# First and last pass of a two-layer kernel: four image rows of one channel in each partition

### What does this kernel compute?

```python
x = x + conv_mish(group_norm(x), kernel)       # layer 0: depthwise 7x7, then y * tanh(softplus(y))
x = x + glcm_gate(group_norm(x), W1, W2)       # layer 1

def group_norm(v, G=32):                       # one group = 2 channels of 256 x 256 pixels
    g = v.reshape(B, G, C // G, H, W)
    m = g.mean((2, 3, 4), keepdims=True); s = g.var((2, 3, 4), keepdims=True)
    return ((g - m) / sqrt(s + 1e-5)).reshape(v.shape)

def glcm_gate(x, W1, W2):
    # histogram of pairs of 8 grey levels in 4 directions -> 16 features per channel
    ...
    return x * (w + 1.0)[:, :, None, None]     # one gate per image and channel
```

### What was edited?

In the first and the last pass the 512 KB of a group are laid out so that partitions 0 to 63 hold four image rows each of the group's first channel and partitions 64 to 127 four rows each of its second: 128 pieces of 4 KB. bn_stats in the first pass still takes 512 elements of each of 128 partitions at a time; a group of the normalization is the two channels together. In the last pass ScalarE now works on partitions 0 to 63 and VectorE on partitions 64 to 127, with 1024 elements in each. `phase_conv` and `phase_pairs` are as before.

```diff
--- before.py
+++ after.py
@@ -159,10 +159,12 @@
     HALVES = IMAGES // HALF
     assert ROW == 2 and W == 256 and GROUPS <= 512 and N_ANG * LOWS == P
 
-    x_g = x.rearrange("b (g c) (p r) w -> (b g) p c (r w)", c=2, r=ROW)
-    out_g = out.rearrange("b (g c) (p r) w -> (b g) p c (r w)", c=2, r=ROW)
+    HALF_P = P // 2
+    x_g = x.rearrange("b (g c) (q r) w -> (b g) (c q) (r w)", c=2, q=HALF_P)
+    out_g = out.rearrange("b (g c) (q r) w -> (b g) (c q) (r w)", c=2, q=HALF_P)
     x1_dram = nc.dram_tensor("x1_dram", (GROUPS, 2, H, W), F32, kind="Internal").ap()
     x1_g = x1_dram.rearrange("g c (p r) w -> g p c (r w)", r=ROW)
+    x1_out = x1_dram.rearrange("g c (q r) w -> g (c q) (r w)", q=HALF_P)
     const = shape_constants()
     const_dram = {n: nc.inline_tensor(a, name=f"const_{n}").ap() for n, a in const.items()}
 
@@ -287,11 +289,12 @@
                 @block.sync
                 def _(sp):
                     for k in range(BUFS):
-                        sp.dma_start(xb[:, k], x_g[k]).then_inc(x_in[k], 16)
+                        sp.dma_start(xb[:, k].rearrange("p c n -> p (c n)"), x_g[k]).then_inc(x_in[k], 16)
                     with sp.Fori(1, GROUPS // BUFS) as i:
                         for k in range(BUFS):
                             sp.wait_ge(x_used, BUFS * (i - 1) + k + 1)
-                            sp.dma_start(xb[:, k], x_g[bass.ds(BUFS * i + k, 1)].rearrange("o p c n -> (o p) c n")
+                            sp.dma_start(xb[:, k].rearrange("p c n -> p (c n)"),
+                                         x_g[bass.ds(BUFS * i + k, 1)].rearrange("o p n -> (o p) n")
                                          ).then_inc(x_in[k], 16)
 
                 @block.vector
@@ -1141,8 +1144,8 @@
         def phase_out():
             with ExitStack() as local:
                 BUFS = 4
-                xb = local.enter_context(nc.sbuf_tensor("out_x", [P, BUFS, 2, PX], F32))
-                yb = local.enter_context(nc.sbuf_tensor("out_y", [P, BUFS, 2, PX], F32))
+                xb = local.enter_context(nc.sbuf_tensor("out_x", [P, BUFS, 2 * PX], F32))
+                yb = local.enter_context(nc.sbuf_tensor("out_y", [P, BUFS, 2 * PX], F32))
                 x_in = [local.enter_context(nc.semaphore(f"out_x_in{k}")) for k in range(BUFS)]
                 stored = [local.enter_context(nc.semaphore(f"out_stored{k}")) for k in range(BUFS)]
                 act_done = local.enter_context(nc.semaphore("out_act_done"))
@@ -1152,21 +1155,21 @@
                 @block.sync
                 def _(sp):
                     for k in range(BUFS):
-                        sp.dma_start(xb[:, k], x1_g[k]).then_inc(x_in[k], 16)
+                        sp.dma_start(xb[:, k], x1_out[k]).then_inc(x_in[k], 16)
                         sp.sem_inc(stored[k], 16)
 
                     def store(i, k):
                         g = BUFS * i + k
                         sp.wait_ge(act_done, g + 1)
                         sp.wait_ge(dve_done, g + 1)
-                        sp.dma_start(out_g[bass.ds(g, 1)].rearrange("o p c n -> (o p) c n"), yb[:, k]
+                        sp.dma_start(out_g[bass.ds(g, 1)].rearrange("o p n -> (o p) n"), yb[:, k]
                                      ).then_inc(stored[k], 16)
 
                     with sp.Fori(0, GROUPS // BUFS - 1) as i:
                         for k in range(BUFS):
                             store(i, k)
-                            sp.dma_start(xb[:, k], x1_g[bass.ds(BUFS * i + BUFS + k, 1)
-                                                           ].rearrange("o p c n -> (o p) c n")
+                            sp.dma_start(xb[:, k], x1_out[bass.ds(BUFS * i + BUFS + k, 1)
+                                                             ].rearrange("o p n -> (o p) n")
                                          ).then_inc(x_in[k], 16)
                     for k in range(BUFS):
                         store(GROUPS // BUFS - 1, k)
@@ -1180,8 +1183,9 @@
                             t = 2 * (BUFS * i + k)
                             act.wait_ge(x_in[k], 16 * i + 16)
                             act.wait_ge(stored[k], 16 * i + 16)
-                            nc.scalar.activation(yb[:, k, 0, :], xb[:, k, 0, :], ACT.Identity,
-                                                 bias=out_shift[:, bass.ds(t, 1)], scale=out_scale[:, bass.ds(t, 1)]
+                            nc.scalar.activation(yb[0:HALF_P, k], xb[0:HALF_P, k], ACT.Identity,
+                                                 bias=out_shift[0:HALF_P, bass.ds(t, 1)],
+                                                 scale=out_scale[0:HALF_P, bass.ds(t, 1)]
                                                  ).then_inc(act_done, 1)
 
                 @block.vector
@@ -1191,8 +1195,8 @@
                             t = 2 * (BUFS * i + k) + 1
                             dve.wait_ge(x_in[k], 16 * i + 16)
                             dve.wait_ge(stored[k], 16 * i + 16)
-                            nc.vector.tensor_scalar(yb[:, k, 1, :], xb[:, k, 1, :], out_scale[:, bass.ds(t, 1)],
-                                                    out_shift[:, bass.ds(t, 1)], ALU.mult, ALU.add
+                            nc.vector.tensor_scalar(yb[HALF_P:P, k], xb[HALF_P:P, k], out_scale[HALF_P:P, bass.ds(t, 1)],
+                                                    out_shift[HALF_P:P, bass.ds(t, 1)], ALU.mult, ALU.add
                                                     ).then_inc(dve_done, 1)
 
         window_offsets = sb("window_offsets", [P, 2 * SIDE_WINDOWS + 1])
```

### What does the profiler show before the change?

One profiled execution on the slowest core, in us unless ns is written; L12 is line 12 of the kernel. 1 busy time (PEld: TensorE's weight loads), 2 busy tenths in 40 slices (PEclk: granted clock), 3 DMA queues, 4 the chain that ended last, 5 costly groups with the idle time before them and its releaser, 6 DMA issues. The chain is left out here.

```text
span 27186.9 us, 1209686 instructions
## 1 busy us (share of the span) xinstructions
PE 23560.0 (87%) x543866; PEld 21518.4 (79%) x543866; DVE 19823.8 (73%) x31392; ACT 18761.2 (69%) x20488; POOL 3.4 (0%) x6
## 2 busy tenths in 40 slices
PE   0677777789999999999999999999999999999900
PEld 0333333369999999999999999999999999999900
DVE  9999999986666766666666666666666766667622
ACT  0666666667777777777777777777777777777633
POOL 0000000000000000000000000000000000000000
PEclk9999999999999999999999999999999999999955
DMA  9444444410000000000000000000000000000099
GB/s 383 109 109 108 109 109 108 109 52 20 20 21 20 21 20 20 21 20 21 20 20 21 20 20 20 20 21 20 20 21 20 21 20 20 21 20 21 17 385 405
DMA packets 1283266, 1749.51 MB, mean 64 GB/s; under 512 B 99888, under 2 KB 754608, under 8 KB 1278896
## 3 DMA queue, kind: packets, MB, share of 16 engines
q1 hardware_dynamic: 1278896, 1678.02, 19.1%
HBM read 1074.17 MB, written 536.87 MB: 59 GB/s over the span
## 5 line engine op out<-in xcount | busy, mean ns | idle before, releaser
L756 PE MATMUL banks<-block_code,low_code 128*128 128x80 fp8e4 x524288 | 18998.1, 202 | 324.2 <-issue 288.0
L756 PEld LDWEIGHTS banks<-block_code,low_code 128*128 128x128 fp8e4 x524288 | 18883.2, 100 | 389.4 <-issue 389.4
L722 ACT ACTIVATE block_code<-comb,plus 128x1024 f32<-128x1024 uint8 x10240 | 10866.3, 1137 | 5011.8 <-PE banks L756 5009.9
L876 DVE TENSOR_SCALAR low_code<-comb 128x1024 f32<-128x1024 uint8 x16384 | 10049.5, 689 | 2560.8 <-PE banks L756 2560.8
L510 PE MATMUL banks<-turned,band 128*128 128x512 f32 (+1 forms) x9216 | 3803.2, 571 | 1168.3 <-DVE turned L526 1168.0
L510 PEld LDWEIGHTS banks<-turned,band 128*128 128x128 f32 x9216 | 1838.7, 204 | 3134.0 <-issue 2076.4
L850 DVE TENSOR_TENSOR comb<-centre,near 128x1024 int16<-128x1024 int16 x2048 | 1420.9, 694 | 3267.9 <-ACT unseen L727 3263.3
L727 ACT ACTIVATE unseen<-comb,limit 128x1024 bf16<-128x1024 uint8 x2048 | 2320.2, 1133 | 0.0
L472 ACT ACTIVATE newton<-newton,one 128x1040 f32<-128x1040 f32 x512 | 594.9, 1162 | 1367.4 <-DVE newton L548 1367.4
L710 ACT ACTIVATE unseen_range<-pair_x,limit 128x1024 bf16<-128x1024 f32 x1024 | 1167.8, 1141 | 70.3
L1183 ACT ACTIVATE out_y<-out_x,out_shift,out_scale 128x512 f32<-128x512 f32 x512 | 416.6, 814 | 915.2 <-DMA out_x<-x_dram 915.2
(11 more groups left out here) (104 smaller groups left out, 8778.9 us busy)
## 6 DMA issues: line engine op xcount, KB each, us to landing
stat_x<-in_x_dram SPq DMA_DIRECT2D x512, 512.0 KB, 9.2
conv_x<-in_x_dram SPq DMA_DIRECT2D x2048, 128.0 KB, 2.9
x_dram<-x SPq DMA_DIRECT2D x2048, 128.0 KB, 2.3
pair_x<-x_dram SPq DMA_DIRECT2D x512, 512.0 KB, 3.3
out_x<-x_dram SPq DMA_DIRECT2D x512, 512.0 KB, 8.6
out_dram<-out_y SPq DMA_DIRECT2D x512, 512.0 KB, 7.9
near<-near SPq DMA_DIRECT2D x512, 127.0 KB
by_col<-const_by_col SPq DMA_DIRECT2D x1, 112.0 KB, 2.1
```

Of the source, the lines that this page charges most:

```text
L722: ins = nc.scalar.activation(block_code[:, a % 2, :, m, :], high, ACT.Identity, bias=plus[:, m:m + 1], scale=float(by))
L756: ins = nc.tensor.matmul(ps[2 * (a % 2) + c][:, 0:BLOCK_COLS], low_bytes[:, a % 2, c * QUADS + i, :], block_bytes[:, a % 2, c * QUADS + i, :],
L876: ins = nc.vector.tensor_scalar(low_code[:, a % 2, :, m, :], comb_bytes(a % 2, 0), float(by), float(add), ALU.mult, ALU.add)
```

### What were the times without the change?

| | |
|---|---|
| median of 3 runs | 27189.79 us (27186.19 to 27192.89) |
| profiled execution | 27188.64 us, its span 27186.9 us |
| busy, share of the span | PE 87%, DVE 73%, ACT 69%, POOL 0% |
| first pass | from the start to about 703 us |
| last pass | about the last 1,320 us |
| DMA, first slice of 40 | 9 tenths, 383 GB/s |
| DMA, last two slices of 40 | 9 tenths, 385 and 405 GB/s |

### What happened to the run time?

The kernel needs nearly the same time, 0.27% less.

The changed kernel takes 27116.31 us (median, 27112.50 to 27125.69), the kernel before, run beside it, 27187.43 us (27185.91 to 27197.16). The ratio is 0.9973, 95% interval [0.9964, 0.9983]: faster by 71 us, 0.27%.

What follows compares the result with a forecast made beforehand. The prediction took VectorE to bound the first pass and the DMA engines the last; -40 (fewer pieces) - 3 (first pass) + 0.4 (longer instructions), about -42 us, gave 27149 us, range 27112 to 27190.

Steps and rivals of the forecast that it cites:

- faster by over 0.2%: Whole kernel: the outcome that the time falls by more than 0.2%, given a chance of 0.32.
- within 0.2%: Whole kernel: the outcome that the time stays within 0.2% of the kernel before, given a chance of 0.62.
- The first pass is bounded by VectorE, the gain there is at most 9.5 us: First pass: VectorE busy 598.03 of 630 us sets the pace; larger pieces return at most 9.5 us, 3 us counted.
- The DMA engines bound the last pass, and half of the pieces is worth 3% of it, 40 us: Last pass: DMA share 1.05, some 1,320 us; halving the pieces gains 0 to 6%, taken as 3%, 40 us.
- the page's 30 us: Last pass: about 3 cycles of overhead per packet, by the Trainium skill, would alone give about 2.3%, 30 us.
- The longer instructions cost about 0.4 us once: Last pass: ScalarE from 814 to about 1141 ns, VectorE 546 to about 1,090, side by side; 0.4 us at the end.
- The strongest way to a slower time, the cycle of four buffers: Last pass: if the 8.6 us landing stays, ScalarE's extra 0.3 us per cycle costs 38 us, 27228 us; slower: chance 0.06.

### Why the time fell inside the range, and where the prediction's steps failed

The forecast was 27149 us, 41 us less than the 27190 before (its terms add up to 42.6 us less). Measured were 27116 us, 71 us less than the kernel before beside it, inside the stated range of 27112 to 27190 and 4 us from its lower end. That it lies inside is in part luck: the range was made for the last pass alone, as 0 to 79 us of gain there, and that pass gave 31.5 us; more than half of the gain came from the first pass, where 3 us were counted. The gain is 0.27%, with an interval of 0.17% to 0.36%; the prediction gave "faster by over 0.2%" a chance of 0.32 and "within 0.2%" one of 0.62, so what was measured is the one it held less likely.

**The main cause.** Both passes were paced by the DMA engines, and they move a 512 KB group faster in 128 pieces of 4 KB than in 256 of 2 KB. The first pass got 38.6 us shorter (387 to 410 GB/s), the last 31.5 us (408 to 417), and all between them 0.4 us. With the pieces put back to 2 KB at the new addresses the kernel took 27170.6 us, so 54 of the 71 us are the pieces' size: 22.9 us in the first pass and 30.2 in the last (1322.9 against 1292.7 us). The other 16 us belong to the first pass and to where its 2 KB pieces landed: with 64 bytes behind each buffer and nothing else changed, the old kernel's first pass ended at 685.4 us in place of 702.5. With 4 KB pieces, padding behind the buffers gave nothing: the loads stayed at 410 GB/s. What in the memory or the engines makes this cost isn't known.

**"The first pass is bounded by VectorE, the gain there is at most 9.5 us" was wrong.** It gained 38.6 us. VectorE was listed as busy 598.03 of 630 us, and only 9.5 of its 44.5 us of idle time were put down to the load, so the rest was taken for something of VectorE's own. With half of the elements in each bn_stats (418 ns and not 685) that pass still ended at 702.1 us: it was bounded by the loads. Two readings of the profile before point to it. The DMA share of this stretch was 1.05, the same as in the last pass, which the prediction rightly called saturated. And the bn_stats follow each other unevenly. These are the ones between 100 and 600 us, before and after the change:

```profile
L303 DVE BATCH_NORM_STATS2 moments<-stat_x 128x512 f32 x739 | 475.4, 685 | 25.4
```

```profile
L306 DVE BATCH_NORM_STATS2 moments<-stat_x 128x512 f32 x783 | 501.2, 685 | 0.0
```

One is listed with 685 ns, yet the second of a group starts 610 ns after the first, as the records overlap. In the same 500 us 739 of them are 677 ns each and 783 are 639 ns each, so from one group to the next it was some 743 ns before and 667 ns after: a wait for the load in every group, in both kernels. Before, half of it stood in the profile as idle time, without a releaser (35.0 us over 512 groups are 68 ns for each); after, none of it did, and VectorE looks fully busy. It still isn't the bound: with its work halved in the kernel after, the pass ended at 663.9 us as well.

**"The DMA engines bound the last pass, and half of the pieces is worth 3% of it, 40 us" had the right mechanism and a size that was a quarter too large.** Measured were 31.5 us, 2.4% of 1324.2. Of these 30.2 us are the pieces: over 512 groups with 16 pieces fewer on each of the 16 engines (256 fewer in a load and its store, if they are shared out evenly), 3.7 ns for a piece. In the first pass 22.9 us over 512 groups and 8 pieces fewer are 5.6 ns for a piece. Why a piece costs more where there are loads alone stays open.

The Trainium skill, "DMA: Bandwidth & Descriptors", section "Why small descriptors are slow (HBM only)", states about 3 cycles of fixed overhead for each packet, from which the prediction worked out 30 us for the last pass, beside its sum. The measured 30.2 us agree with it. One fixed cost for a packet doesn't fit both passes, with 3.7 ns in the last and 5.6 ns in the first. The prediction would have been nearer in that term with the page's 30 us, and no nearer in the other, since it had the wrong bound there.

**"The longer instructions cost about 0.4 us once" is less than the runs can resolve, and both durations were misjudged.** ScalarE's operation went from 814 to 1240 ns, where 1141 was forecast from an activation that writes bf16; the activation of 128x1024 that writes f32 takes 1227 ns in the kernel before (pair_x, line 700). VectorE's went from 546 to 816 ns, not to 1090: the second 512 elements cost 270 ns. Neither matters beside 2.50 us for a group. **The strongest way to a slower time, the cycle of four buffers, did not come.** The loads' landing shrank from 8.6 to 8.0 us while the operations got longer, and with eight buffers in place of four the last pass took 1292.7 us again.

### What carries over to other kernels?

Before an engine that is 95% or even 100% busy is called the bound, look at the DMA share of the same stretch, and compare the starts of its instructions where they follow at once (here the two of one group) with those across a wait: waits of some tens of ns for a load stood in the profile without a releaser here, or behind overlapping records not at all. Where a stream is paced by the DMA engines, lay it out so that a partition gets its bytes as one run: from 2 to 4 KB was worth 2% to 3% of such a stage here at equal bytes, and the longer operations of the other engines (1240 ns at most) cost nothing that could be seen beside 2.50 us for a group. To tell the size of the pieces from the order of the addresses, put some bytes of padding between the pieces, but test the padding by itself too.

### What did the runs show of the hardware?

- The distance of two buffers in SBUF can matter to loads of 2 KB pieces: 387 GB/s with buffers 4096 bytes apart, 398 GB/s with 4160 bytes, everything else equal (and 398 with 4224). Loads of 4 KB pieces went at 410 GB/s with 4096 as with 4224 bytes. With loads and stores side by side in 2 KB pieces it was 408 GB/s with 4096 bytes and, at the new addresses, with 4224. Other distances were not tried.
- A packet of 2 KB took 84 ns and one of 4 KB 159 ns (medians of the trace's records) where loads and stores ran side by side.
- A bn_stats of 128x512 f32 that follows another at once starts 610 ns after it, though its record is 685 ns long: the share of busy time was 100% in a stretch in which VectorE waited for every load.
- The order in which the loads take the DRAM addresses (2 KB of one channel and 2 KB of another 256 KB on, or all 512 KB in a row) made no difference in the first pass: 686.0 and 686.8 us with the same padding.
- In pieces of 2 and 4 KB the 16 engines moved 387 to 410 GB/s with loads alone, and 408 to 420 with loads and stores side by side (420 with eight buffers in place of four); in pieces of 1 KB 367 and 385, where SyncE's issue may have had a part.
- An f32 tensor_scalar of VectorE took 546 ns for 512 elements of each of 128 partitions and 816 ns for 1024 elements of each of 64.
